# The term D x of a state-space scan as one more matrix in TensorE's sum

### Which function is being tuned?

```python
dt = softplus(dt_raw * w_dt + b_dt)
A_bar = exp(dt[..., None] * A)
Bx = dt[..., None] * Bp[:, :, None, :] * xc[..., None]
h = a * h + bx                       # for each time step
y = sum(h * c[:, None, :], axis=-1)  # over n, 16 states
y = y + xc * D_param
y = y * silu(z)
return y @ W_out + residual
```

### What does the change do?

The eight diagonal matrices of D (128 x 128 for each channel group) are made once, on POOL. PE's sum over n begins with the diagonal times xc, and the identity times the products follow. The gate on DVE keeps one operation, the product of ys and silu(z). The counts of the semaphore `gate_dve` halve. To make room, the buffer dt_pos goes (Relu is written into the place of u, which is free then), and small columns share tiles.

```diff
@@ class Ffn, class SecondNorm @@
+        columns = sb(f"{name}_columns", [P, 6], f32)
...
+        self.minus_mean, self.ln_var, self.rstd, self.shift = (columns[:, i:i + 1] for i in range(4))
...
+        d_diag = sb("d_diag", [P, CH, P])
...
-        dt_pos = sb("dt_pos", [P, BT])
...
-            return (g - (1 if c < SHARED else 2) * CH + 1) * 2
+            return g - (1 if c < SHARED else 2) * CH + 1
...
+            for k in range(CH):
+                pool.tensor_scalar(d_diag[:, k, :], ident[:, :], d_par[:, k:k + 1], None, ALU.mult)\
+                    .then_inc(pool_consts, 1)
...
-                pool.tensor_tensor(dt[:, p, :], dt[:, p, :], dt_pos[:, :], ALU.add).then_inc(dt_ready, 1)
+                pool.tensor_tensor(dt[:, p, :], dt[:, p, :], u[:, p, :], ALU.add).then_inc(dt_ready, 1)
...
-                    wait(act, dt_ready, g)
-                    act.activation(dt_pos[:, :], dt_raw[:, :], ACT.Relu, scale=w_dt[:, c:c + 1],
+                    wait(act, bx_ready, (g - 1) * PAIRS)
+                    act.activation(u[:, p, :], dt_raw[:, :], ACT.Relu, scale=w_dt[:, c:c + 1],
...
+            pe.wait_ge(pool_consts, 5 + CH)
...
                 if i == 0:
-                    wait(pe, gate_dve, (b * CH + k) * 2)
+                    pe.wait_ge(xc_ready, b * CH + k + 1)
+                    wait(pe, gate_dve, b * CH + k)
+                    pe.matmul(ys[:, :], d_diag[:, k, :], xc(b % B_SZ, k), start=True, stop=False)
...
-                    ins = pe.matmul(ys[:, :], ident[:, :], prod[:, pair % PRODS, h, :], start=i + h == 0,
-                                    stop=i + h == PAIRS)
+                    ins = pe.matmul(ys[:, :], ident[:, :], prod[:, pair % PRODS, h, :], start=False,
+                                    stop=i == PAIRS - 1 and (added or h == 1))
...
             def gate(g, k, par):
 
-                y, x, z = ys[:, :], xc(par, k), zs[par % 2][:, k, :]
+                z = zs[par % 2][:, k, :]
                 dve.wait_ge(summed, (g + 1) * PAIRS)
-                dve.wait_ge(xc_ready, g + 1)
-                dve.scalar_tensor_tensor(out=y, in0=x, scalar=d_par[:, k:k + 1], in1=y, op0=ALU.mult,
-                                         op1=ALU.add).then_inc(gate_dve, 1)
-                yield
-                dve.wait_ge(gate_dve, 2 * g + 1)
                 dve.wait_ge(zs_ready, g + 1)
-                dve.tensor_tensor(z, y, z, ALU.mult).then_inc(gate_dve, 1)
+                dve.tensor_tensor(z, ys[:, :], z, ALU.mult).then_inc(gate_dve, 1)
                 yield
```

More of the change, by code:

```diff
@@ L105, in __init__ @@
         self.qT = sb(f"{name}_qT", [P, KM, P], f32)
+        columns = sb(f"{name}_columns", [P, 6], f32)
         if two_pass:
-            self.total = sb(f"{name}_total", [P, 1], f32)
-            self.squares = sb(f"{name}_squares", [P, 1], f32)
+            self.total, self.squares = columns[:, 4:5], columns[:, 5:6]
         else:
             self.stats = sb(f"{name}_stats", [P, 6], f32)
[L111 to L115, removed]
+            self.mv = columns[:, 4:6]
+        self.minus_mean, self.ln_var, self.rstd, self.shift = (columns[:, i:i + 1] for i in range(4))
         self.act = sem(f"{name}_act")
@@ L132, in __init__ @@
         self.x, self.xn = x, xn
[L133 to L139, removed]
+        columns = sb("mid_columns", [P, 10], f32)
+        self.total, self.squares, self.minus_mean, self.gain = (columns[:, i:i + 1] for i in range(4))
+        self.ln_vars, self.roots, self.shifts = (columns[:, i:i + 2] for i in (4, 6, 8))
         self.dve = sem("mid_dve")
@@ L173, in build @@
         d_par = sb("d_par", [P, CH])
[L174 to L177, removed]
+        d_diag = sb("d_diag", [P, CH, P])
+        constants = sb("constants", [P, 4])
+        ln_eps, ln_rms_eps, minus_tiny, reset = (constants[:, i:i + 1] for i in range(4))
         b_all = sb("b_all", [P, NS, BT])
@@ L895, in post_part @@
                             pe.wait_ge(w_out_loaded, 16)
-                            pe.wait_ge(gate_dve, (pb + 1) * CH * 2)
+                            pe.wait_ge(gate_dve, (pb + 1) * CH)
                             pe.wait_ge(params_ready, min(pb + 2, BLOCKS))
@@ L1041, in pre_steps @@
                     dve.wait_ge(softplus, (g + 1) * SP_STEPS)
-                    dve.tensor_tensor(dt[:, 0, :], dt[:, 0, :], dt_pos[:, :], ALU.add).then_inc(dt_ready, 1)
+                    dve.tensor_tensor(dt[:, 0, :], dt[:, 0, :], u[:, 0, :], ALU.add).then_inc(dt_ready, 1)
                     yield
```

### What did one profiled run look like?

One profiled execution on the slowest core, in us unless ns is written; L12 is line 12 of the kernel. 1 busy time (PEld: TensorE's weight loads), 2 busy tenths in 40 slices (PEclk: granted clock), 3 DMA queues, 4 the chain that ended last, 5 costly groups with the idle time before them and its releaser, 6 DMA issues. The chain is left out here.

```text
span 4509.6 us, 36981 instructions
## 1 busy us (share of the span) xinstructions
PE 3828.4 (85%) x8720; PEld 1617.5 (36%) x8720; DVE 4190.0 (93%) x3437; ACT 3109.1 (69%) x6741; POOL 3576.7 (79%) x2651
## 2 busy tenths in 40 slices
PE   5678998989889898988979889798988979899766
PEld 2233433434333343433434333343433334343322
DVE  2599999999999999999999999999999999999994
ACT  3676767677686776768677676766767677676652
POOL 1487887878888888888878888888888888788793
PEclk7898999989999899999989999999999989899889
DMA  2302012130211213012121301213021121301200
GB/s 70 113 26 106 28 36 101 43 106 28 99 40 42 99 38 106 30 51 90 38 104 35 111 24 40 99 40 106 32 75 63 43 98 38 108 28 34 87 14 14
DMA packets 126153, 279.89 MB, mean 62 GB/s; under 512 B 23392, under 2 KB 23392, under 8 KB 125936
## 3 DMA queue, kind: packets, MB, share of 16 engines
q1 hardware_dynamic: 125936, 277.54, 18.5%
HBM read 242.85 MB, written 34.64 MB: 62 GB/s over the span
## 5 line engine op out<-in xcount | busy, mean ns | idle before, releaser
L501 POOL TENSOR_TENSOR bx<-u,b_all 128x1024 f32<-128x1024 f32 x1024 | 2411.0, 2358 | 633.7 <-DVE hs L1126 607.2
L1126 DVE TENSOR_TENSOR_SCAN hs<-hs,bx 128x1024 f32<-128x1024 f32 x1024 | 2343.8, 2289 | 63.1 <-ACT hs L667 48.1
L857 PE MATMUL ys<-prod,ident 128*128 128x512 f32 x3584 | 1760.6, 629 | 274.5 <-DVE prod L1103 193.6
L667 ACT ACTIVATE hs<-dt,neg_a 128x512 f32<-128x512 f32 x2048 | 1331.8, 682 | 33.1
L1103 DVE TENSOR_TENSOR prod<-hs,c_all 128x1024 f32<-128x1024 f32 x1024 | 1245.6, 1216 | 36.3 <-issue 21.5
L857 PEld LDWEIGHTS ys<-prod,ident 128*128 128x128 f32 x3584 | 687.0, 199 | 1233.5 <-issue 777.5
L663 ACT ACTIVATE states<-hs 128x2 f32<-128x2 f32 x1022 | 170.9, 167 | 915.2 <-DVE prod L1103 911.9
L817 PE MATMUL pre_bank<-xnT,w_in 128*128 128x512 f32 x1024 | 469.6, 602 | 2.1 <-ACT zs L740 2.1
L817 PE MATMUL xb<-xnT,w_in 128*128 128x512 f32 x1024 | 465.2, 597 | 3.9 <-ACT zs L740 2.1
L817 PE MATMUL post_bank<-w_out,zs 128*128 128x512 f32 x1024 | 460.5, 593 | 5.3 <-DVE post_x L992 2.9
L817 PE MATMUL pre_bank<-ffn_wT,pre_qT 128*128 128x512 f32 x512 | 305.5, 753 | 113.9 <-ACT xnT L719 112.2
(11 more groups left out here) (118 smaller groups left out, 3528.8 us busy)
## 6 DMA issues: line engine op xcount, KB each, us to landing
w_in<-in_L_attn_W_in SPq DMA_DIRECT2D x256, 256.0 KB, 2.6
b_all<-params_d SPq DMA_DIRECT2D x128, 512.0 KB, 7.2
c_all<-params_d SPq DMA_DIRECT2D x128, 512.0 KB, 7.1
pre_x<-in_L_attn_x SPq DMA_DIRECT2D x64, 256.0 KB, 2.8
skip_d<-pre_l SPq DMA_DIRECT2D x64, 256.0 KB, 2.0
post_x<-skip_d SPq DMA_DIRECT2D x64, 256.0 KB, 2.7
out_dram<-post_x SPq DMA_DIRECT2D x64, 256.0 KB, 2.1
dt_raw<-params_d SPq DMA_DIRECT2D x16, 256.0 KB, 3.5
```

Source lines behind the costliest of these rows:

```text
L501: pool.tensor_tensor(bx[:, (m + 1) % 2, :, :], u[:, k % 2, :].rearrange("p (o t) -> p o t", o=1).to_broadcast((P, 2, BT)), b_all[:, 2 * q: ...
L667: act.activation(hs[:, n % RING, h, :], dt[:, k % 2, :], ACT.Exp, scale=neg_a[:, k, 2 * q + h:2 * q + h + 1]).then_inc(decay_ready, 1)
L857: ins = pe.matmul(ys[:, :], ident[:, :], prod[:, pair % PRODS, h, :], start=i + h == 0, stop=i + h == PAIRS)
L1126: dve.tensor_tensor_scan(hs[:, m % RING, :, :].rearrange("p h t -> p (h t)"), hs[:, m % RING, :, :].rearrange("p h t -> p (h t)"), bx[:, m ...
```

### How long did it take before?

| What | us |
|---|---|
| time, median of 3 runs | 4510.5 (4506.55 to 4510.67) |
| profiled execution, its time | 4512.92 |
| profiled execution, its span | 4509.6 |
| ACT busy | 3109.1 (69%) |
| POOL busy | 3576.7 (79%) |
| POOL bx, idle before it until a scan ends | 607.2 |
| DVE scan, idle before it until ACT's decays are there | 48.1 |

### What did the forecast say?

The prediction took DVE to bound the kernel: 4510 less 93 us of gate work makes 4417, and 10 to 15 us given back for waits on PE makes 4430 us, 8 times in 10 between 4402 and 4470.

### Faster or slower?

The edit hardly moved the run time (+0.31%).

The change made the kernel a little slower: 4523.47 us (median of 7 runs, 4519.69 to 4526.45) against 4509.64 us (7 runs, 4506.55 to 4510.67). The ratio is 1.0031, with a 95% interval of 1.002 to 1.0042.

A forecast was written before the change was run, and what follows sets the result against it.

The forecast's parts named there:

- DVE bounds the kernel where the change acts: In the gate, DVE sets the pace, so removing one of its two operations saves 93.5 us, 4510 to 4417.
- gave back 10 to 15: Where PE is full, DVE catches up with it and waits, returning some 10 to 15 us of the saving.
- Most of PE's addition should fall into idle time: On PE, the added matmuls' about 63 us mostly fit into its 680 us idle, as ys comes back earlier.
- The price of the matmul: On PE, 128 new matmuls into ys at 0.49 us each cost about 63 us.
- The other side: Full PE holds back DVE's products through four prod buffers; its 63 us add, 93 become waits: about 4550 us; slower 0.07.
- DVE's work: In the gate, the first operation over 128 channel groups goes, 46.8 + 46.7 = 93.5 us less work on DVE.
- the single PSUM bank of the sum: Bank ys comes back to PE earlier, as the gate ends with its first operation; no separate size given.
- the one-off diagonals: Eight diagonals made on POOL lie in the start, when POOL waits anyway; no cost counted.

### Why was the prediction wrong?

The prediction was 4430 us, with faster at 0.88; measured were 4523.47 us against 4509.64.

**The main cause.** Taking D x off DVE is worth only 42.5 us, and putting it on PE costs 53.9 us. This was measured by doing each part by itself: with the shorter gate and no matmul (D x left out) the kernel took 4468.32 us, with the matmul and the old gate (D x twice) 4564.66 us, beside 4510.79 us for the kernel before. Both have the moved buffers of the change in them; these are not the cause, as with the buffers moved and D x on PE in the last three channel groups alone the kernel took 4492.15 us, and each of the slots 5 to 47 of a block (one slot for each scan) was within 0.18 us of the kernel before.

**"DVE bounds the kernel where the change acts": the step that failed.** From it the prediction took the whole 93.5 us of DVE's operation off the time, and gave back 10 to 15. It was read from DVE's 93% and from windows in which it worked 24.8 of 25 us. A busy engine is not always the one that sets the pace. A block of 512 time steps is 64 slots, one scan in each, 8 for each channel group. In some slots the scan already waits for ACT's decays, or these are ready only just in time, and there a faster DVE only arrives earlier. In the run with the shorter gate and no matmul DVE was busy 92.1 us less, and 46.1 us of that were lost again to waiting. The waits of the kernel before hinted at where: its scans waited 48.1 us in all for decays, most of it at three places of every block. One of these has nothing to do with PE: before the scan of slot 13 ACT works through a table load, three silus and a table load, and the matmul alone leaves the slot before it at 5.12 us (5.13 before), while the shorter gate alone makes it 0.71 us longer, nearly all of the 0.79 us that it saved three slots earlier. That loss was made good soon after: slots 14 and 16 together became 0.69 us shorter. What stayed lost was lost mainly in slots 19, 27 and 38, which grew by 1.09, 0.96 and 0.78 us, against 6.01 us that the eight gates of a block saved. At the end of slots 19 and 38 a scan waited for ACT's decays (1.25 and 1.26 us a block, before 0.14 and 0.48), and in slot 27 a residual add waited for PE (1.22, before 0.27).

**"Most of PE's addition should fall into idle time": wrong.** PE's 680 us of idle time are real, but in the first five of the eight channel groups they do not lie where the matmul stands. PE and ACT serve each other in a fixed order: ACT cannot make the next decays before it has copied out a projection, and PE computes the projections behind its sums, without a gap in such a stretch (20.30 of 20.30 us busy). So the matmul's 0.86 us reach the scans through ACT: in slots 30 and 38 of a block the matmul alone adds 0.88 and 0.86 us, and over the whole change the scans' wait for ACT went from 48.1 to 123.0 us. With D x on PE in the last three channel groups alone, where PE has caught up and waits for DVE's products, the kernel took 4492.15 us, faster than before; with D x on PE in the first five alone it took 4545.95 us, slower than the whole change. The same operation has both signs, by where it stands.

**The price of the matmul: mis-sized.** The prediction divided 1760.6 us by 3584 and took 0.49 us for one matmul. The 3584 are instructions, and a float32 matmul is two of them: the program has 1792 matmuls there (in each of 16 blocks 48 products in two halves, and 16 whose halves POOL adds first). One takes 0.86 us at the full granted clock, more than the 0.73 us of the DVE operation that it replaces. PE's busy time rose by 84.0 us, where 63 were forecast. PE's other work took less time than before, at a mean granted clock of 0.937 against 0.931: with the shorter gate and no matmul, also at 0.937, the same 8720 instructions took 3811.0 us. Against that the change has 101.4 us more, 0.79 us for each matmul.

**The other side** was named: PE, full in places, holds back DVE's products through the four buffers between them, its 63 us fall on the path and all of the saving turns into waits, about 4550 us (4510 + 63 would be 4573). The direction was right, but 42.5 us of the saving did count, and the way was mostly another. The four buffers matter at slot 4 alone, where the product needs a buffer whose sum stands behind the new matmul (its wait went from 1.30 to 2.65 us a block); the larger part goes through ACT's queue. With the matmul alone slot 4 grew by 1.30 us: 0.86 of the matmul, and 0.45 as the projection ahead of it ran longer at the 1.2 GHz level of the granted clock (over 16 blocks some 7 of the 53.9 us, an estimate; why it ran longer there stays open).

**What held.** DVE's work fell by 90.2 us, close to the 93.5 us of the two rows of the operation in the profile before, the single PSUM bank of the sum came back earlier (PE's wait for the gate fell from 55.3 to 41.8 us; it was 40.3 with the shorter gate alone and 57.6 with the matmul alone), and the one-off diagonals (4.8 us on POOL) cost nothing that shows: the first scan began at 172.70 us, before at 172.75.

### What carries over to other kernels?

Where several engines are over 80% busy, a span average or a 25 us window does not say which of them sets the pace. Lay the slots of one period side by side and ask, for each place where an operation leaves one engine and enters another, who is waiting for whom there; the saving and the cost are then added only over the slots in which that engine is the last to arrive. And price a new instruction by an instruction of the same kind in the timeline, from its start to the next one's start, after comparing the profile's count with the program's.

### What did the runs show of the hardware?

A float32 matmul of 128 x 128 by 512 columns appears as two instructions that start 0.43 us apart, 0.86 us in all, in a stretch with a granted clock of 1.00, the level of 2.4 GHz. That is about 1030 cycles for 512 columns in each, four cycles a column in all. The Trainium skill, in "FP8 and Floating Point Precision", section "TensorE Precision Notes", says that true FP32 takes four passes through the PE array. The trace's four cycles a column agree with that, and it shows that the profile counts a float32 matmul as two instructions.

At a granted clock of 0.50, the level of 1.2 GHz, the same kind of instruction started about 0.85 us after the one before it. In block 13 of the kernel before, a projection began at that level after PE had waited 5.04 and 3.41 us for ACT within the 12 us before it, and ended at 1.00, its instructions 0.43 us apart.
